# A convolution accumulated in PSUM, five rotating banks, reordered first loads, and two loads moved to GpSimd's queue

### What is the reference?

```python
xn = _layernorm(x)                                   # x: (2, 8192, 2048)
z, xBC, dt = split(xn @ W_in.T)                      # 4096, 6144, 64 columns
conv = conv_b
for k in range(4):
    conv = conv + xp[:, k:k + l, :] * conv_w[:, k]   # over time
x_, B, C = split(silu(conv))
dt = softplus(dt + dt_bias);  A = -exp(A_log)
y = _chunked_scan(x_, dt, A, B, C, D)                # state carried along the sequence
y = group_norm(y * silu(z)) * norm_weight
s = y @ W_out.T
h = fwht(xn * SU_ug) / 64
h = silu(h @ W_gate.T * sg) * (h @ W_up.T * su)      # 8192 wide
g = silu(fwht(h * SU_dp) / 64 @ W_down.T * sd)
return x + s * g
```

### What does the change do?

In the prefix, ACCP is gone: ScalarE scales the projection's bank in place, VectorE adds the other taps there, and silu reads the bank. Five banks rotate in place of three, a bank is free when its silu is done, and the layer norm's transposes, the pair's and the decay weights' are put into other banks. The weights have four buffers in place of three, and the state's product runs seven steps behind in place of six. The first three layer norm loads are issued ahead of the constants, the first barrier is dropped, and each engine waits for the constants it needs; GpSimd's first weight loads wait for the third layer norm tile. In the down projection the loads of X2 and YN go from SyncE's queue to GpSimd's, and VectorE squares the first item of the second half after the turn, not before it. Several semaphores are merged, and ScalarE's first two output copies wait for D_OUT.

```diff
-            WPF = [sp_(f"WPF{i}", [128, 16, 128], BF16) for i in range(3)]
+            WPF = [sp_(f"WPF{i}", [128, 16, 128], BF16) for i in range(4)]
-            ACCP = [sp_(f"ACCP{i}", [128, LCP], F32) for i in range(3)]
...
         def sp_consts(s):
+            s.dma_start(out=IDENT[:], in_=ident_c).then_inc(C_ID, 16)
+            for k in range(3):
+                ln_load(s, k)
             for dst, src in CONSTS:
                 s.dma_start(out=dst, in_=src).then_inc(C_LD, 16)
-            s.wait_ge(C_LD, 16 * len(CONSTS))
...
-        LAG_TP, LAG_ST = 4, 6
+        LAG_TP, LAG_ST = 4, 7
...
         def pool_prefix(g):
+            g.wait_ge(LN_LD[2], 16)
             g.dma_start(out=WPDT[:], in_=d_windt).then_inc(C_PL, 16)
-            for u in range(3):
+            for u in range(4):
                 g.dma_start(out=WPF[u][:], in_=d_win[32 + u // 2 + 8 * (u % 2)]).then_inc(P_WC[u], 16)
...
+        def ln_bank(k, h):
+            return 7 if k < 4 and h else 6
...
-                    if n >= 3:
-                        t.wait_ge(P_EV, n - 2)
+                    if n >= 5 and (n - 5) % 17 == 0:
+                        t.wait_ge(P_EV, n - 4)
+                    elif n >= 5:
+                        t.wait_ge(P_SL, 16 * ((n - 5) // 17) + (n - 5) % 17)
                     ins = None
                     for k in range(16):
...
-                        ins = t.matmul(PS[n % 3][0:64 if idx == 0 else 128, :], lhs, XNP[c % 2][:, k, :],
+                        ins = t.matmul(PS[n % 5][0:64 if idx == 0 else 128, :], lhs, XNP[c % 2][:, k, :],
                                        start=(k == 0), stop=(k == 15))
...
-            a.activation(XBC[u % 6][:], ACCP[u % 3][:], AF.Silu, bias=CONVB[:, mi:mi + 1]).then_inc(P_SL, 1)
+            a.activation(XBC[u % 6][:], PS[(17 * (u // 16) + u % 16 + 1) % 5][:, :], AF.Silu, bias=CONVB[:, mi:mi + 1]).then_inc(P_SL, 1)
...
                         if u >= 3:
                             a.wait_ge(P_CV, 3 * (u - 2))
-                            a.wait_ge(P_SL, u - 2)
...
                         a.copy(RAW[u % 3][:, 0:3], CARRY[(c + 1) % 2][:, mi, :])
-                        a.copy(RAW[u % 3][:, 3:3 + LCP], PS[n % 3][:, :])
-                        a.copy(CARRY[c % 2][:, mi, :], PS[n % 3][:, LCP - 3:LCP])
-                        a.activation(ACCP[u % 3][:], PS[n % 3][:, :], AF.Copy, scale=CONVW[:, mi, 3:4]).then_inc(P_EV, 1)
+                        a.copy(CARRY[c % 2][:, mi, :], PS[n % 5][:, LCP - 3:LCP])
+                        a.copy(RAW[u % 3][:, 3:3 + LCP], PS[n % 5][:, :]).then_inc(P_RW, 1)
+                        a.wait_ge(P_RW, u + 1)
+                        a.activation(PS[n % 5][:, :], PS[n % 5][:, :], AF.Copy, scale=CONVW[:, mi, 3:4]).then_inc(P_EV, 1)
...
         def dve_conv(v, n):
...
-            raw, acc = RAW[u % 3], ACCP[u % 3]
+            raw, acc = RAW[u % 3], PS[n % 5]
             v.wait_ge(P_EV, n + 1)
             for k in range(3):
                 if k >= 1:
                     v.wait_ge(P_CV, 3 * u + k)
-                v.scalar_tensor_tensor(acc[:], raw[:, k:k + LCP], CONVW[:, mi, k:k + 1], acc[:],
+                v.scalar_tensor_tensor(acc[:, :], raw[:, k:k + LCP], CONVW[:, mi, k:k + 1], acc[:, :],
                                        ALU.mult, ALU.add).then_inc(P_CV, 1)
...
         def pool_down(g):
...
+                if w == 16:
+                    g.wait_ge(D_MM, 30)
+                    pool_x2_load(g, 2)
+                if w == 17:
+                    g.wait_ge(D_MM, 32)
+                    pool_x2_load(g, 3)
...
+                if w == 1:
+                    g.wait_ge(F_OUT[0], 16 * 32)
+                    g.wait_ge(F_OUT[1], 16 * 31)
+                    pool_x2_load(g, 0)
+                    g.wait_ge(F_U, NSTEP)
+                    pool_x2_load(g, 1)
...
         def dve_down(v):
             for n, (half, m, x) in enumerate(GROUPS):
                 if n % 32 < 2:
                     dve_turn(v, 2 * half + n % 32)
-                if n == 0:
-                    dve_item_square(v, 0)
-                if n + 1 < 64:
+                if n % 32 == 0:
+                    dve_item_square(v, n)
+                if n % 32 != 31:
                     dve_item_square(v, n + 1)
...
             @block.tensor
             def _(t):
+                pe_prefix(t)
                 barrier(t, 1)
-                pe_prefix(t)
```

More of the change, by code:

```diff
@@ L240, in build_program @@
         C_LD = sem("C_LD")
+        C_ID = sem("C_ID")
+        C_MS = sem("C_MS")
         C_PL = sem("C_PL")
@@ L250, in build_program, with wait_consts, dve_decay_consts @@
         ]
+        def wait_consts(e):
+            e.wait_ge(C_LD, 16 * len(CONSTS))
         def sp_consts(s):
+            s.dma_start(out=IDENT[:], in_=ident_c).then_inc(C_ID, 16)
+            for k in range(3):
+                ln_load(s, k)
             for dst, src in CONSTS:
                 s.dma_start(out=dst, in_=src).then_inc(C_LD, 16)
-            s.wait_ge(C_LD, 16 * len(CONSTS))
         def pool_consts(g):
             g.dma_start(out=DROW[:], in_=d_Drow).then_inc(C_PL, 16)
-            g.wait_ge(C_PL, 16)
         def act_consts(a):
-            a.wait_ge(C_LD, 16 * len(CONSTS))
+            wait_consts(a)
             a.activation(NAH[:], NAH[:], AF.Exp).then_inc(C_EXP, 1)
         def dve_consts(v):
-            v.memset(EPSC[:], EPS)
             v.memset(ONEC[:], 1.0)
             v.memset(ONESB[:], 1.0)
+            v.memset(EPSC[:], EPS).then_inc(C_MS, 1)
+        def dve_decay_consts(v):
+            wait_consts(v)
             v.wait_ge(C_EXP, 1)
-            v.tensor_scalar_mul(AH[:], NAH[:], -1.0)
+            v.tensor_scalar_mul(AH[:], NAH[:], -1.0).then_inc(C_MS, 1)
+            v.wait_ge(C_MS, 2)
         LN = [(d_upfx, 128 * i, 0, 128 * i) for i in range(4)]
@@ L310, in build_program @@
         LN_EV = sem("LN_EV")
-        P_WC = sems("P_WC", 3)
-        P_WL = sems("P_WL", 3)
+        P_WC = sems("P_WC", 4)
+        P_WL = sems("P_WL", 4)
         P_MM = sem("P_MM")
         P_EV = sem("P_EV")
-        P_WBK = sems("P_WBK", 3)
+        P_WBK = sems("P_WBK", 4)
         P_CV = sem("P_CV")
+        P_RW = sem("P_RW")
         P_SL = sem("P_SL")
@@ L342, in wpf_load @@
             mi = u % 16 // 2 + 8 * (u % 2)
-            s.dma_start(out=WPF[u % 3][:], in_=wpfx_scr[mi]).then_inc(P_WL[u % 3], 16)
+            s.dma_start(out=WPF[u % 4][:], in_=wpfx_scr[mi]).then_inc(P_WL[u % 4], 16)
         def sp_prefix(s):
-            for k in range(6):
+            for k in range(3, 7):
                 ln_load(s, k)
-            ln_load(s, 6)
             for n in range(NST):
@@ L352, in sp_prefix @@
                 if idx > 0 and u < 16:
-                    s.wait_ge(P_WC[u % 3], 16 * (u // 3 + 1))
-                    s.dma_start(out=wpfx_scr[u // 2 + 8 * (u % 2)], in_=WPF[u % 3][:]).then_inc(P_WBK[u % 3], 16)
+                    s.wait_ge(P_WC[u % 4], 16 * (u // 4 + 1))
+                    s.dma_start(out=wpfx_scr[u // 2 + 8 * (u % 2)], in_=WPF[u % 4][:]).then_inc(P_WBK[u % 4], 16)
                 if n == 16:
-                    for slot, cnt in enumerate((6, 5, 5)):
+                    for slot, cnt in enumerate((4, 4, 4, 4)):
                         s.wait_ge(P_WBK[slot], 16 * cnt)
-                if idx > 0 and 16 <= u + 3 < 16 * NCHP:
+                if idx > 0 and 16 <= u + 4 < 16 * NCHP:
                     s.wait_ge(P_MM, n + 1)
-                    wpf_load(s, u + 3)
+                    wpf_load(s, u + 4)
                 if n >= 1 and (n - 1) % 17 in NORM_AT:
@@ L366, in pool_prefix @@
         def pool_prefix(g):
+            g.wait_ge(LN_LD[2], 16)
             g.dma_start(out=WPDT[:], in_=d_windt).then_inc(C_PL, 16)
-            for u in range(3):
+            for u in range(4):
                 g.dma_start(out=WPF[u][:], in_=d_win[32 + u // 2 + 8 * (u % 2)]).then_inc(P_WC[u], 16)
             for n in range(NST + LAG_ST):
[L371 to L375, removed]
+                u = n + 3
+                if 4 <= u < 16:
+                    g.wait_ge(P_MM, u - 2)
+                    g.wait_ge(P_WBK[u % 4], 16 * (u // 4))
+                    g.dma_start(out=WPF[u % 4][:], in_=d_win[32 + u // 2 + 8 * (u % 2)]).then_inc(P_WC[u % 4], 16)
                 P = pair_at(n, LAG_TP)
@@ L409, in pe_ln @@
                 t.wait_ge(LN_NRM, k + 1)
-            if k >= 1:
+            if k >= 4:
+                t.wait_ge(LN_EV, 2 * k + h)
+            elif k >= 1:
                 t.wait_ge(LN_EV, 2 * k - 1 + h)
@@ L419, in pe_pair_tp @@
             t.wait_ge(P_SL, 2 * P + 2)
-            if P >= 1:
+            if P % 8 == 0:
+                t.wait_ge(G_WT, P // 8 + 1)
+            else:
                 t.wait_ge(G_EV, P)
@@ L439, in pe_prefix @@
         def pe_prefix(t):
+            t.wait_ge(C_ID, 16)
             for k in range(4):
@@ L490, in act_ln_rstd @@
             p = k % 3
-            a.wait_ge(LN_NV, k + 1)
+            a.wait_ge(LN_NV, 2 * k + 2)
```

(84 more changed lines are left out.)

41 lines of the change are left out of this document (12 added, 29 removed).

### What does the profiler show before the change?

How to read it: one execution, slowest core, us unless ns; L and a number is a source line. 1 busy time by engine, 2 the same in 40 slices (tenths; PEclk the granted TensorE clock), 3 DMA queues, 4 the chain that set the end, 5 groups by cost and what they waited for, 6 DMA issues and landing times.

```text
span 5836.8 us, 81396 instructions; the slowest of 8 cores (5811.6 to 5836.8 us)
## 1 busy us (share of the span) xinstructions
PE 5525.0 (95%) x29073; PEld 2601.0 (45%) x29073; DVE 2812.0 (48%) x2936; ACT 2378.5 (41%) x3565; POOL 779.9 (13%) x766
## 2 busy tenths in 40 slices
PE   4888888899999999999999999999989997999999
PEld 2444444444555444444444444444434443444444
DVE  4899999846664061355555555555532113111111
ACT  4777777633333221333333333333334334333000
POOL 1565665600000000000000000000000000000000
PEclk9999999999999999999999999999999998999999
DMA  7665565423333333545455545455465656557554
GB/s 161 169 163 152 156 163 146 112 65 80 73 80 78 73 74 79 120 123 136 122 131 126 132 122 137 120 130 128 120 179 124 141 139 172 140 138 221 137 130 120
DMA packets 366121, 745.65 MB, mean 128 GB/s; under 512 B 27938, under 2 KB 234530, under 8 KB 345250
## 3 DMA queue, kind: packets, MB, share of 16 engines
q1 hardware_dynamic: 321394, 538.45, 31.1%
q0 software_dynamic: 41648, 201.61, 20.0%
q10 hardware_dynamic: 2688, 0.40, 0.0%
HBM read 798.55 MB, written 143.40 MB: 161 GB/s over the span
## 4 chain that ended last, share of the span: by engine, by line
PE 80%; DMA 6%; DVE 6%; issue 3%; SPq 2%; POOL 2%; ACT 1%; POOLq 0%; DVEq 0%; ACTq 0%
PE ps L730 19%; PE ps L1023 15%; PE ps L1031 15%; PE ps L1367 14%; PE ps L1490 8%; PE ps L460 3%; DVE ACCP L605 3%; DMA WPF<-wpfx_scr 3%; POOL XWG L387 2%; SPq L1289 2%; PE ps L1037 1%; DMA wpfx_scr<-WPF 1%; DMA WD<-wdown_blk 1%; PE ps L1344 1%; PE ps L1002 1%
## 5 line engine op out<-in xcount | busy, mean ns | idle before, releaser
L730 PE MATMUL ps<-XN,WB 128*128 128x512 bf16 (+2 forms) x5632 | 1110.2, 359 | 0.0
L1023 PE MATMUL ps<-X,WGT 128*128 128x512 bf16 x4096 | 928.5, 380 | 8.2 <-DMA WGT<-wgate_blk 7.1
L1031 PE MATMUL ps<-X,WUP 128*128 128x512 bf16 x4096 | 925.8, 379 | 0.0
L460 PE MATMUL ps<-XNP,WPF 128*128 128x512 bf16 x3072 | 720.4, 391 | 81.5 <-DMA WPF<-win_blk 41.4
L730 PEld LDWEIGHTS ps<-XN,WB 128*128 128x128 bf16 x5632 | 547.7, 97 | 559.8 <-issue 0.4
L605 DVE SCALAR_TENSOR_TENSOR ACCP<-RAW,CONVW,ACCP 128x512 f32<-128x512 bf16 x576 | 647.1, 1128 | 42.7 <-ACT ACCP L530 2.1
L1207 DVE SCALAR_TENSOR_TENSOR HPB<-ps,WUS,GTT 128x512 bf16<-128x512 f32 x256 | 192.0, 750 | 961.9 <-PE ps L1037 959.6
L1031 PEld LDWEIGHTS ps<-X,WUP 128*128 128x128 bf16 x4096 | 400.8, 98 | 483.3
L1023 PEld LDWEIGHTS ps<-X,WGT 128*128 128x128 bf16 x4096 | 390.3, 98 | 473.5 <-issue 10.2
L387 POOL TENSOR_TENSOR XWG<-XTC,WTQ 128x512 bf16<-128x512 bf16 x384 | 506.0, 1348 | 412.3 <-DVE XTC L669 371.5
L460 PEld LDWEIGHTS ps<-XNP,WPF 128*128 128x128 bf16 x3072 | 299.7, 100 | 453.9 <-issue 136.7
(11 more groups left out here) (175 smaller groups left out, 5857.0 us busy)
## 6 DMA issues: line engine op xcount, KB each, us to landing
WPF<-wpfx_scr SPq DMA_DIRECT2D x176, 512.0 KB, 4.6
CSREP<-cs_scr SPq DMA_DIRECT2D x64, 1024.0 KB, 5.7
WD<-wdown_blk POOLq DMA_DIRECT2D x32, 2048.0 KB, 14.4
LNU<-u_pfx SPq DMA_DIRECT2D x48, 1024.0 KB, 8.0
WB<-win_blk POOLq DMA_DIRECT2D x80, 512.0 KB, 5.2
WGT<-wgate_blk POOLq DMA_DIRECT2D x64, 512.0 KB, 5.1
WUP<-wup_blk POOLq DMA_DIRECT2D x64, 512.0 KB, 5.8
ECSREP<-ecs_scr SPq DMA_DIRECT2D x64, 512.0 KB, 5.7
```

The costliest lines, as they stand in the source:

```text
L460: ins = t.matmul(PS[n % 3][0:64 if idx == 0 else 128, :], lhs, XNP[c % 2][:, k, :], start=(k == 0), stop=(k == 15))
L730: ins = t.matmul(PS[n % 4][0:128 if i >= 1 else 64, 0:w], lhs, XN[:, k, o:o + w], start=(k == 0), stop=(k == 15))
L1023: ins = t.matmul(PS[bank_g(n)][:, :], WGT[p][:, k, :], X1[:, k, cols], start=(k == 0), stop=(k == 15))
L1031: ins = t.matmul(PS[bank_u(n)][:, :], WUP[p][:, k, :], X1[:, k, cols], start=(k == 0), stop=(k == 15))
```

### What were the times without the change?

| | before |
|---|---|
| three runs | 6770.73, 6775.67 and 5836.87 us |
| profiled execution: its own time | 5838.31 us |
| span of the slowest core (2) | 5836.8 us |
| spans of all cores | 5811.6 to 5836.8 us |
| mean granted TensorE clock of the cores | 0.982 to 0.986 |
| TensorE busy | 5525.0 us (95%) |
| VectorE, ScalarE, GpSimd busy | 48%, 41%, 13% |
| convolution steps of the prefix (VectorE, L605) | 576, together 647.1 us, mean 1128 ns |
| weighing of x (GpSimd, L387) | 384, together 506.0 us, mean 1348 ns |

### What happened to the run time?

The kernel now needs 1.6% less time.

| | before | after |
|---|---|---|
| time | 5836.87, 5845.62 us | 5738.43, 5745.57 us |
| ratio, 95% interval | | 0.9837 [0.9813, 0.9862] |
| span of the slowest core in the profile | 5836.8 us (core 2) | 5744.0 us (core 0) |
| TensorE, VectorE busy | 5525.0, 2812.0 us | 5470.3, 2593.9 us |
| mean of eight cores: first projection matmul | 56.9 us | 47.6 us |

The kernel is 1.6% faster, about 95 us by the ratio and 99 us by the means of the times given. The lower four rows are read from the starts of TensorE's matmuls in the two profiles, as means of the eight cores: 75 us came out of the prefix (9 of them before its first projection matmul), 17 out of the down projection, nothing anywhere else.

The account below looks back on a forecast made before the run. The prediction took TensorE's own work to set the pace once VectorE had slack. Its terms, 95 (prefix) + 8 (start) + 33 + 6 (down projection), made 142 us off 5837, or 5695 us, range 5640 to 5765 us.

Parts of the forecast that it names:

- the start: Kernel start: layer norm loads ahead of constants take about 12 us off the 48.0 us wait, 41.4 us stays; 8 us net.
- VectorE's steps shared SBUF with GpSimd: Prefix convolution: VectorE and GpSimd meet at SBUF; PSUM accumulation brings steps to 680 to 760 ns, some 220 us less VectorE time.
- TensorE's own work sets the pace: Prefix: with some 220 us less VectorE time, VectorE has slack and TensorE gets back only its waits.
- 95 of 116 us: Prefix: TensorE's waits, 77.4 us for GpSimd's weighted x and 38.8 us for weights read back, lose about 95 us.
- the down projection's 39 us: Down projection: the 33.5 us wait goes as VectorE turns the second half first; the first turn gains some 6 us.
- the steps in PSUM stay near 1.1 us: Rival, prefix: a shared bank keeps steps slow; with ScalarE's waits and later weights, about 5860 us; no chance of its own.
- The other one: Rival, prefix: only half of the first stage's waits go, about 5740 us, within 2% (that outcome had 0.27).

### Why was the prediction right in kind and too high in size?

The change made the kernel 1.6% faster, from 5837 and 5846 us to 5738 and 5746. Forecast were 5695 us and a gain of 142 us, with 0.69 for more than 2%; the time lies in the range given, but the outcome was the one that had 0.27. Of the sum, the prefix fell 29 us short, the down projection 22, and the start came out 1 us better.

**What the time came from.** Two parts of the prefix made most of the gain, and neither is the whole of it. With three weight buffers in place of four the kernel was 63 us faster than before, and 99 with four; the two numbers are from different chips, so the buffer's 36 us are an estimate. The accumulation in PSUM together with the seventh step (the state's product runs seven steps behind the projection in place of six) is worth 35 us with four buffers (both undone 5799 us, unchanged 5764 us on the same chip) and 53 us with three (5865 and 5812 us on another). Of these the lag alone, put back to six, cost nothing that shows (5771 us on a chip where the kernel before took 5870, again 99 under it), and the accumulation alone, put back into SBUF, cost 21 us more there (5792). With all three undone 10 us of the 99 were left, although the start and the down projection still gained 22 to 26; the other parts of the prefix therefore cost an estimated 12 to 16 us.

**Right: VectorE's steps shared SBUF with GpSimd.** The step said that the excess was the two engines meeting at SBUF and that PSUM would bring the steps to 680 to 760 ns. They went to a mean of 752 ns, and GpSimd's products from 1348 to 1064 ns. In the trace before, steps with no GpSimd product in flight took 749 ns and overlapped ones 1342; with the accumulation put back in SBUF the mean was 1095 ns again. The Trainium skill, page "SBUF — State Buffer", section "SBUF: two separate sides", says that VectorE and GpSimd share a pair of ports held for a whole instruction, and that a VectorE operation with two SBUF inputs meets a GpSimd operation that reads SBUF. By that rule one input in PSUM ends the meeting; the trace agrees, 752 ns with GpSimd at work and 753 without; how long the ports are held no run here shows.

**Wrong: "TensorE's own work sets the pace", and with it 95 of 116 us.** This is the term that failed. TensorE's two waits in the prefix, 77.4 us for GpSimd's weighted x and 38.8 for the weights read back from DRAM, were added up, and 95 of their 116 us were to go. The first went (4.3 us left); the second grew to 54.6, and 25 us of waits for VectorE's copies of the transposes came in, where there were 1.3. The change had put the layer norm's transposes, which took turns in two banks, into one; whether these waits come from that was not tested. The prefix after its first projection matmul gave 66 us, not 95. Nor were all of them waits, as the step said: 47 were, and 19 came from a shorter busy time of TensorE, of which the clock can account for some 7 (its lower level, half the higher, stood for 93 us in place of 107; an estimate from these two); the rest stays open.

The main cause of what was missing is the wait for weights, and what stands behind it is not the number of buffers or VectorE but a tiny transfer: in each chunk 64 decay factors of 4 bytes are written to DRAM, and for some 13 us after it the loads crawl, at 8 to 61 GB/s in the chunk looked at closest. With that write done in the first chunk only, the wait for weights read back was gone, a chunk took 76.3 us where it took 84 to 85 on the same chip, and the kernel 5671 us, 199 us under before and some 100 under its nearest relative there, the changed kernel with a lag of six. The slow convolution hid a part of this: with three buffers and on one chip the wait for weights was 61 us beside the convolution in SBUF and the lag of six, and 99 beside the fast one. The fourth buffer then covered a part. The prediction took the wait for weights as a matter of depth without asking why loads that land in 4.6 us in the median are ever late.

**Right in sum: the start.** Forecast were 8 us net, 12 off the wait for the normalised tiles less a cost of the later weights. The first projection matmul came 9.3 us earlier (mean of the cores). The parts did not come as said: the four waits for the normalised tiles fell by 8.7 us, from 48.0 to 39.3, and the wait for the first weights, which was to stay at 41.4 us, fell to 32.7; so the 8 are in part luck.

**Wrong: the down projection's 39 us.** The step said that the 33.5 us wait at the second half's turn would go since VectorE turns first, and 6 us at the first turn. Both waits went (33.5 us, and 14.6 at the first turn), yet the stretch became only 17 us shorter: moving X2 into GpSimd's queue put the second weight block of that half behind a quarter of X2, and TensorE waited 21.6 us (26.4 on another core) for it. With the block asked for first, the stretch took 1011 us where it took 1033 and the longest such wait was 4.2 us. The queue's order could have been read from the diff: the load of X2 stands ahead of the weights' in the same loop pass.

**The rivals.** That the steps in PSUM stay near 1.1 us because ScalarE and VectorE share a bank did not come about: ScalarE's scaling in the bank took 662 ns against 701 into SBUF, and no step of the convolution was longer than 758 ns; sharing a bank cost nothing that shows. The other one, that only half of the prefix's waits go and the time is about 5740 us, met the time. It named no cause for it, and its 5740 us still held the down projection's 39 us; so it met it in part by luck.

### What carries over to other kernels?

When an engine's wait is taken away, ask of each of the others why it is as long as it is, and count only those whose cause the change removes; the waits of one chain cover one another, and their sum is not the gain. When loads are late, lay the bytes moved per microsecond beside the issues: a stretch in which the DMA engines are busy and move little points to what was issued just before it. When a load moves to another engine's queue, write down what stands behind it there.

### What did the runs show of the hardware that was not expected?

A write of 256 bytes to DRAM as 64 pieces of 4 bytes went with some 13 us in which other transfers, 4 KB each, took up to 11.6 us apiece in place of a median of 0.16; where the write was left out of the later chunks none took over 1.7 us, and the kernel took 5671 us where its nearest relative on that chip, the changed kernel with a lag of six, took 5766 to 5779. The Trainium skill, page "DMA: Bandwidth & Descriptors", section "Specifications", gives 512 bytes as the least size for full rate, with a read-modify-write below it. That would make the write itself slow, and no run here shows a read-modify-write; that the write holds up the loads on another queue is what the runs here show, and why it does stays open.

The granted clock went with the waits: over 300 to 600 us of core 2 it was 0.94 with three buffers, where TensorE was busy for 263 us, 0.98 in the changed kernel (281.5 us) and 1.00 with the single decay write (290.5 us). With that write TensorE's idle time in the prefix fell by 63 us and its busy time by 27 besides, so a wait taken from it gave back more than its own length.
